# A quarter of the edge gates made in the second attention phase, and a quarter of the attention weighing given to VectorE

## Chip, cores and metric

One of the cores of a Trainium2 chip runs the whole program. The time is that of one execution on the device, in microseconds (us). Engines are named as in the profile: PE is TensorE (PEld its weight loads), DVE VectorE, ACT ScalarE, POOL GpSimd, SP SyncE, which here only starts DMAs.

## What is computed

12500 nodes with 256 features, 200000 edges sorted by their target `dst`, 64 attributes per edge. Two graph layers, each behind a layer norm and a relu, each added to the features:

```python
h = jnp.maximum(_layernorm(x, axis=-1), 0.0)
# layer 0: two attention layers (W1, al1, ar1, then W2, al2, ar2 with residual)
feat = (h @ W).reshape(N, H, D)                      # H = 4 heads of D = 64
e = jax.nn.leaky_relu(el[src] + er[dst], NEG_SLOPE)  # el = sum(feat * al), er = sum(feat * ar)
ex = jnp.exp(e - segment_max(e, dst)[dst])
a = ex / segment_sum(ex, dst)[dst]
rst = segment_sum(feat[src] * a, dst)
...
# layer 1: messages
gate = jax.nn.sigmoid(jax.nn.silu(rbf @ W1 + b1) @ W2 + b2)   # rbf: the edge attributes
msg = gate * h[src]
aggr = jax.ops.segment_sum(msg, dst, num_segments=h.shape[0])
upd = jax.nn.silu(jnp.concatenate([h, aggr], axis=-1) @ U1 + c1) @ U2 + c2
```

The gate depends on the edge attributes and weights alone, and on nothing that the attention layers compute.

## The kernel before

All steps run as phases in one program, with a barrier of semaphores between them: setup, project 1 (products with W1), attention 1, project 2, attention 2, renew (residual, layer norm), messages, finish. Attention 1 lies at about 521 to 2790 us of the trace, attention 2 at 3075 to 5320, messages at 5599 to 8650.

Each of the three long phases goes through the edges in *visits*: 128 edges that go to one tile of 128 target nodes. There are 104 iterations (NI) of 16 visits (U). The order of instructions on each engine is written by hand; engines wait for each other by counted semaphores, and buffers of an iteration are doubled.

**Attention** (`attend`, L848 to L1160, called once per layer). POOL gathers the rows of the 128 source nodes of a visit by an indirect DMA (L957), into the buffer of the iteration after next, and holds for the sums that free it (every second visit). ACT multiplies each of the 4 heads of a row by its weight in place (*weighing*, L1039: four copies with a scale per visit). PE multiplies a one-hot matrix (`hot`, 128 edges by 128 targets, made by DVE at L1054) with the weighed rows (*sums*, L1004), into one of four PSUM banks, and DVE adds that to the accumulator of the target tile (*add*, L1132 for visit 0, L1136 for the others).

Between the visits of iteration i the engines *prepare* the weights of iteration i + 1, step by step: PE transposes the source terms (`elT`, L976, when all 16 gathers have landed); DVE makes two running maxima along the edges (L1071, L1072) and their ends (L1073, L1074); PE L987; DVE carries maxima over visits (L1078 to L1083); PE brings the target terms (L982) and start values (L990); DVE makes the maxima again with these (L1093 to L1097); PE turns them back (L993, L994); DVE takes the difference (`high` L1101 to `diff` L1107); ACT's Exp makes the weights (L1028, L1029). PE at L997 and DVE at L1111 to L1119 make a factor `keep` for visit 0. Which visit a step follows is set by `after` in PE's and DVE's blocks: PE's steps follow sums 5, 6, 7, 9, 11 and 15, DVE's follow adds 0, 4, 5, 6, 8, 10, 12 and 14, and the one-hot matrices adds 1, 2, 3 and 13. At the beginning of an iteration DVE loads 16 tile numbers into registers.

**Messages** (`pass_messages`, L1313 to L1580). A *quad* is 4 visits; the iteration has 4. PE turns the attributes of a quad (*turn*, L1418), DVE copies them from PSUM (`rbfT`, L1521), PE multiplies by W1 (*first*, L1428), ACT applies silu (L1481), PE multiplies by W2 in two halves c with the bias as a product of its own (*second*, L1441 and L1443), ACT applies tanh (L1488; sigmoid is taken from it), DVE multiplies gate and gathered rows (*weigh*, L1529), PE sums (L1451), DVE adds (L1547). first runs two quads ahead and second one quad ahead of the sums. POOL gathers (L1398), SP loads 16 blocks of attributes per iteration.

Of the kernel before, what the change touches and what calls it, by code (L numbers as in the profile page):

```python
# [13 lines left out]
P = 128  # L14
F = 256
# [7 lines left out]
G4 = 4  # L23
BIG = 1.0e30
# [25 lines left out]
class LoopLinked:  # L50
# [5 lines left out]
    def run(self, ins):  # L56
        self.n += 1
        assert self.n <= self.per
        ins.then_inc(self.sem, 1)
        self.eng.wait_ge(self.sem, self.turn * self.per + self.n)  # L60

# [785 lines left out]
def attend(nc, S, K, M, er3, acc, layer, attr=None):  # L847
# [7 lines left out]
    with ExitStack() as ctx:  # L855
# [11 lines left out]
        tile_r = sb("tile_r", [1, S.V], I32)  # L867
# [25 lines left out]
        psR = ps("psR", [P, 512])  # L893
        psS = ps("psS", [P, 512])
# [10 lines left out]
        ready = sem("ready")  # L905
        passed_pe, passed_pool = sem("passed_pe"), sem("passed_pool")
        CREDIT = BANKS
        block = phase_block(nc, ctx, sem)

        def el_of(p):  # L910

            return G[:, p, :, :].rearrange("p u (h d) -> p (u h) d", d=HW)[:, :, D]

        @block.sync
        def _(sp):
# [11 lines left out]
            sp.dma_start(tile_r[:, :], M.tile.rearrange("(o n) -> o n", o=1)).then_inc(tiles_up, 16)  # L927
            tables(0, 0)
            tables(1, 1)
            with sp.Fori(0, NI // 2) as j:  # L930
                for p in range(2):
# [5 lines left out]
                    tables(i + 2, p)  # L937
                    if attr is not None:
# [5 lines left out]
            sp.wait_ge(tiles_up, 16)  # L944
            for p in range(2):
                sp.wait_ge(tables_up[p], (NI // 2 + 1) * 16 * TABLES)
                sp.wait_ge(index_up[p], (NI // 2 + 1) * 16)
# [20 lines left out]
        def _(pe):  # L968
# [31 lines left out]
            def sums(i, p, u):  # L1000
                pe.wait_ge(weighed, i * U + u + 1)

# [3 lines left out]
            pe.wait_ge(tiles_up, 16)  # L1006
            pe.wait_ge(ready, 1)
            for _ in prepare(0, 0, 0):
                pass

            after = {5, 6, 7, 9, 11, 15}
            with pe.Fori(0, NI // 2) as j:
                for p in range(2):
# [3 lines left out]
                    for u in range(U):  # L1017
                        sums(i, p, u)
                        if u in after:
                            next(steps, None)  # L1020
# [4 lines left out]
        def _(act):  # L1025
# [4 lines left out]

            weights(0, 0)
            with act.Fori(0, NI // 2) as j:
                for p in range(2):
                    i = j * 2 + p
                    act.wait_ge(weights_up, i + 1)
                    for u in range(U):
# [4 lines left out]
                        if u == U - 1:  # L1041
# [3 lines left out]
        def _(dve):  # L1045
# [76 lines left out]

            def add(i, p, u):
# [14 lines left out]

            dve.memset(apart[:, :, P:P + 1], 0.0)
# [4 lines left out]
            dve.wait_ge(tiles_up, 16)  # L1144
# [167 lines left out]
def pass_messages(nc, S, K, M, attr, W1_d, b1_d, W2_d, b2_d, acc):  # L1312
# [5 lines left out]
    Q = 4  # L1318
    with ExitStack() as ctx:
# [5 lines left out]
        rbf = sb("rbf", [P, 2, U, NR])  # L1325
# [25 lines left out]
        CREDIT = 4  # L1351
        block = phase_block(nc, ctx, sem)

        @block.sync
        def _(sp):
            regs = [sp.alloc_register(f"sp_block{u}") for u in range(U)]
# [11 lines left out]
            def tables(i, p):  # L1368
                sp.dma_start(index[:, p, :], M.src_col[:, bass.ds(i * U, U)]).then_inc(index_up[p], 16)
                sp.dma_start(local_c[:, p, :], M.local_col[:, bass.ds(i * U, U)]).then_inc(tables_up[p], 16)  # L1370
                sp.load(regs, block_r[0:1, bass.ds(i * U, U)])
                for u in range(U):
# [5 lines left out]
            with sp.Fori(0, NI // 2) as j:  # L1378
                for p in range(2):
# [4 lines left out]
                    sp.wait_ge(turned, i * (U // Q) + U // Q)  # L1384
                    tables(i + 2, p)
            for p in range(2):
                sp.wait_ge(tables_up[p], (NI // 2 + 1) * 16 * (U + 1))
# [21 lines left out]
        def _(pe):  # L1409
            def turn(q, p, s, j):  # L1410

                if s == 0:
                    hold(pe, tables_up[p], j * (16 * (U + 1)) + 16 * (U + 1), passed_pe)
                if not (isinstance(q, int) and q == 0):
                    pe.wait_ge(rbfT_up, q)
                for k in range(2):
                    both = rbf[:, p, s * Q + 2 * k:s * Q + 2 * k + 2, :].rearrange("p v r -> p (v r)")
# [3 lines left out]
            def first(q):  # L1421
                pe.wait_ge(rbfT_up, q + 1)
                if not (isinstance(q, int) and q == 0):
# [417 lines left out]
```

## Time and profile before

| | |
|---|---|
| three runs | 9014.81, 9005.1, 9012.79 us; median 9012.79 |
| profiled execution | 9013.89 us, its span 9012.2 us |
| iterations of attention 1, attention 2, messages | 104 each |
| busy over the span | PE 77%, DVE 63%, ACT 54%, POOL 58% |

The rows below are from the trace of the profiled execution. In windows, an engine's busy time is followed by its number of instructions, and PEclk is the granted TensorE clock as a share of 2.4 GHz. In waits, the idle time of the engine ahead of a line is put down to the instruction that released it. Matmuls overlap: a next one can start before the one ahead has ended, so starts are a better measure than durations.

### The profile page before, as it was taken

Reading aid. Unit: us, or ns where it says so; the run is one execution under the profiler, and the core shown is the slowest. Engines: PE = TensorE matmul, PEld = TensorE weight load, DVE = VectorE, ACT = ScalarE, POOL = GpSimd, SP = SyncE. Lnnn points to the kernel's source line nnn. Section 1 sums busy time; section 2 is a strip of 40 time slices with the busy share of each in tenths; the row PEclk is TensorE's granted clock in tenths of the full one; section 3 lists DMA queues with packets and bytes.
Section 4 is the critical chain, followed back from the end, with each engine's and each line's share of the span. In section 5 each row is a group of like instructions: output and inputs, shape, how many; then the busy total and the mean of one; then the engine's idle time right before and its main releaser. Section 6 shows DMA issues by size and latency. Waiting matters only on the chain. (4 is left out here: it accounts for less than half of the span.)

```text
span 9012.2 us, 168073 instructions
## 1 busy us (share of the span) xinstructions
PE 6943.0 (77%) x31426; PEld 4860.8 (54%) x31427; DVE 5661.9 (63%) x16641; ACT 4835.1 (54%) x17083; POOL 5209.3 (58%) x5301
## 2 busy tenths in 40 slices
PE   0557777777776477778777740999999999999989
PEld 0434444444444344444444420777777777777778
DVE  4357777777776577777777777555555555555533
ACT  0347777777774277777777764333333333333322
POOL 1057777777774377777777742555555555555520
PEclk8766666677767767766777665999999999999999
DMA  3235555555553344444444455333333333333333
GB/s 57 94 111 146 150 146 151 147 150 147 151 146 119 108 130 129 130 128 130 130 130 127 130 149 175 89 93 92 91 90 91 94 91 92 91 90 92 94 99 111
DMA packets 752416, 1061.75 MB, mean 118 GB/s; under 512 B 451804, under 2 KB 540938, under 8 KB 750682
## 3 DMA queue, kind: packets, MB, share of 16 engines
q0 software_dynamic: 266736, 753.44, 29.9%
q1 hardware_dynamic: 485562, 307.90, 12.5%
q14 instruction: 28, 0.23, 0.0%
q8 instruction: 10, 0.16, 0.0%
q10 hardware_dynamic: 80, 0.02, 0.0%
HBM read 976.45 MB, written 137.16 MB: 124 GB/s over the span
## 5 line engine op out<-in xcount | busy, mean ns | idle before, releaser
L957 POOL DMA_INDIRECT attend_G<-table,attend_index x3392 | 3391.3, 1000 | 1167.1 <-issue 862.5
L1004 PE MATMUL attend_psP<-attend_G,attend_hot 128*128 128x260 f32 x6656 | 2824.9, 557 | 554.9 <-DVE all_acc L1136 176.4
L1039 ACT ACTIVATE attend_G<-attend_G 128x64 f32<-128x64 f32 x13312 | 3199.9, 334 | 6.8
L1398 POOL DMA_INDIRECT messages_G<-h,messages_index x1696 | 1663.5, 981 | 1390.7 <-PE messages_psP L1451 1013.7
L1004 PEld LDWEIGHTS attend_psP<-attend_G,attend_hot 128*128 128x128 f32 x6656 | 1535.1, 262 | 1166.3 <-ACT attend_G L1039 708.7
L1443 PE MATMUL messages_psG<-messages_W,messages_hidden 128*128 128x256 f32 x6672 | 1673.6, 380 | 0.0
L1136 DVE TENSOR_TENSOR all_acc<-all_acc,attend_psP 128x260 f32 x3120 | 1313.2, 421 | 191.5 <-DVE all_acc L1136 54.0
L1443 PEld LDWEIGHTS messages_psG<-messages_W,messages_hidden 128*128 128x128 f32 x6672 | 1145.0, 192 | 188.4 <-issue 0.3
L1529 DVE SCALAR_TENSOR_TENSOR messages_G<-messages_gate,messages_G 128x512 f32<-128x512 f32 x834 | 583.2, 699 | 939.4 <-ACT messages_gate L1488 939.4
L1488 ACT ACTIVATE messages_gate<-messages_psG 128x512 f32<-128x512 f32 x834 | 498.0, 597 | 1223.5 <-PE messages_psG L1443 1221.0
L1481 ACT ACTIVATE messages_hidden<-messages_psH,messages_b 128x256 f32<-128x256 f32 x1672 | 654.7, 474 | 627.4 <-PE messages_psH L1428 627.4
L1547 DVE TENSOR_TENSOR all_acc<-all_acc,messages_psP 128x256 f32 x1664 | 697.6, 419 | 296.3 <-DVE messages_G L1529 176.7
L1451 PE MATMUL messages_psP<-messages_G,messages_hot 128*128 128x256 f32 x3328 | 854.5, 380 | 0.0
L1028 ACT ACTIVATE attend_shrink<-attend_old 1x4 f32<-1x4 f32 x210 | 42.9, 204 | 1252.9 <-DVE attend_diff L1107 1252.9
L1451 PEld LDWEIGHTS messages_psP<-messages_G,messages_hot 128*128 128x128 f32 x3328 | 634.1, 191 | 84.1
L1054 DVE TENSOR_TENSOR attend_hot<-all_col,attend_local_c 128x512 f32<-128x512 f32 x840 | 576.0, 686 | 0.0
L1428 PE MATMUL messages_psH<-messages_rbfT,messages_W 64*128 64x256 f32 x3344 | 475.8, 403 | 88.9 <-DVE messages_rbfT L1521 88.9
L976 PE MATMUL attend_psA<-all_ident,attend_G 128*64 128x128 f32 x210 | 83.4, 397 | 515.9 <-DMA attend_G<-table,attend_index 513.3
L1441 PE MATMUL messages_psG<-messages_b_wide,messages_ones_wide 128*128 128x256 bf16 x1668 | 459.8, 276 | 2.4 <-ACT messages_hidden L1481 2.4
L1428 PEld LDWEIGHTS messages_psH<-messages_rbfT,messages_W 64*128 64x128 f32 x3344 | 290.8, 187 | 251.7 <-issue 213.9
L1418 PE MATMUL messages_psX<-all_ident,messages_rbf 128*128 128x128 f32 x836 | 160.3, 274 | 303.3 <-DMA messages_rbf<-attr 303.3
L976 PEld LDWEIGHTS attend_psA<-all_ident,attend_G 128*64 128x64 f32 x210 | 30.2, 144 | 616.1 <-issue 616.1
(221 smaller groups left out, 6510.9 us busy)
## 6 DMA issues: line engine op xcount, KB each, us to landing
attend_local_b<-local_row SPq DMA_DIRECT2D x212, 512.0 KB
attend_G<-table,attend_index POOLq DMA_INDIRECT x3392
messages_rbf<-attr SPq DMA_DIRECT2D x1696, 32.0 KB
attr<-in_edge_attr_dram SPq DMA_DIRECT2D x104, 480.0 KB
messages_G<-h,messages_index POOLq DMA_INDIRECT x1696
table<-project_row POOLq DMA_DIRECT2D x48, 520.0 KB, 3.5
h<-project_h POOLq DMA_DIRECT2D x24, 512.0 KB, 3.2
renew_hin<-h SPq DMA_DIRECT2D x24, 512.0 KB, 3.8
```

Of the source, the lines that this page charges most:

```text
L957: pool.indirect_dma_start(G[:, p, u, :], None, M.table, bass.IndirectOffsetOnAxis(index[:, p, u:u + 1], 0))\
L1004: pe.matmul(psP[:, u % BANKS, 0:ROW], hot[:, p, u, :], G[:, p, u, :], start=True, stop=True).then_inc(summed, 1)
L1039: ins = act.activation(row, row, ACT.Copy, scale=G[:, p, u, h * HW + D:h * HW + HW])
L1054: dve.tensor_tensor(hot[:, p, part, :], K.col[:, :].unsqueeze(1).broadcast_to([P, U // 4, P]), local_c[:, p, part].unsqueeze(2).broadcast_ ...
L1136: ins = dve.tensor_tensor(s, s, psP[:, u % BANKS, 0:ROW], ALU.add)
L1398: pool.indirect_dma_start(G[:, p, u, :], None, M.h3, bass.IndirectOffsetOnAxis(index[:, p, u:u + 1], 0))\
L1428: mm = pe.matmul(psH[:, n, m * 2 * P:(m + 1) * 2 * P], W1[rows, m * P:m * P + P], rbfT[rows, :], start=True, stop=True)
L1443: mm = pe.matmul(out, hidden[:, s % 2, m, e:e + P], W2[:, m, :], start=False, stop=(m == 1))
L1451: pe.matmul(psP[:, c, k, :], hot[:, p, s * Q + v, :], G[:, p, s * Q + v, :], start=True, stop=True).then_inc(summed, 1)
L1481: ins = act.activation(hidden[:, s, m, n * 2 * P:(n + 1) * 2 * P], psH[:, n, m * 2 * P:(m + 1) * 2 * P], ACT.Silu, bias=b1[:, m:m + 1])
L1529: dve.scalar_tensor_tensor(G[:, p, u:u + 2, :], gate[:, c, :, :], 1.0, G[:, p, u:u + 2, :], ALU.add, ALU.mult)\
L1547: dve.tensor_tensor(a, a, psP[:, c, v % 2, :], ALU.add).then_inc(added, 1)
```

## The change

1. Attention 2 also makes the gates of the first quad of each iteration, for the messages phase, and stores them in a table `M.gates` in DRAM (512 KB per iteration). SP loads 4 blocks of attributes and stores the gates; PE has turn after sums 0, first after sums 3, second after sums 8 and 10; DVE the copy after add 1; ACT silus after weighing visit 6, tanh after visits 10 and 11.
2. In both attention phases ACT weighs visits 0 to 11, and DVE visits 12 to 15, in pairs, after adds 7 and 9. Three PSUM banks of the preparation become one.
3. In messages the first quad (s = 0) takes its gates from the table, by one DMA per iteration; PE, ACT and DVE compute three quads. In s = 2 PE has no turn and first, in s = 3 no second, and ACT does both tanh of the last quad ahead of the next silus.

```diff
@@ attend @@
-        top_p, old_p, keep_p = psR[:, 0:R], psR[0:1, P:P + R], psS[:, 0:2 * H]
+        top_p, old_p, keep_p = psE[:, 3 * R:4 * R], psE[0:1, 4 * R:5 * R], psE[:, 5 * R:5 * R + 2 * H]
...
+        OWN = U - U // 4
+        PAIR = 2
...
                     tables(i + 2, p)
+                    if gates is not None:
+                        sp.wait_ge(gate_turned, i + 1)
+                        attributes(i + 2, p)
+                        sp.wait_ge(gates_up, 2 * i + 4)
+                        sp.dma_start(M.gates[bass.ds(i * P, P), :], gate[:, p, :, :].rearrange("p v f -> p (v f)"))\
+                            .then_inc(gate_stored[p], 16)
...
             def sums(i, p, u):
-                pe.wait_ge(weighed, i * U + u + 1)
+                if u < OWN:
+                    pe.wait_ge(weighed, i * OWN + u + 1)
+                else:
+                    pe.wait_ge(weighed_dve, i * ((U - OWN) // PAIR) + ((u - OWN) // PAIR + 1))
...
+            def gate_turn(i, p, j):
+                hold(pe, rbf_up[p], j * (16 * QUAD) + 16 * QUAD, passed_gate)
+                pe.wait_ge(gates_up, 2 * i + 2)
+                for k in range(2):
+                    both = rbf[:, p, 2 * k:2 * k + 2, :].rearrange("p v r -> p (v r)")
+                    mm = pe.transpose(psH[:, 0, k * P:k * P + P], both, K.ident[:, :])
+                mm.then_inc(gate_turned, 1)
+            def gate_first(i):
+                pe.wait_ge(gate_rbfT_up, i + 1)
...
+            def gate_second(i, c):
+                if c == 0:
+                    pe.wait_ge(gate_hidden_up, 2 * i + 2)
...
                         sums(i, p, u)
+                        if gates is not None:
+                            if u == 0:
+                                gate_turn(i, p, j)
+                            if u == 3:
+                                gate_first(i)
+                            if u in (8, 10):
+                                gate_second(i, (u - 8) // 2)
                         if u in after:
...
                     act.wait_ge(weights_up, i + 1)
-                    for u in range(U):
+                    for u in range(OWN):
...
                         ins.then_inc(weighed, 1)
-                        if u == U - 1:
+                        if gates is not None:
+                            if u == 6:
+                                silus(i)
+                            if u >= OWN - 2:
+                                tanh(i, p, j, u - (OWN - 2))
+                        if u == OWN - 1:
                             weights(i + 1, 1 - p)
...
+            def gate_copy(i):
+                dve.wait_ge(gate_turned, i + 1)
+                dve.tensor_copy(rbfT[:, :], psH[:, 0, 0:2 * P]).then_inc(gate_rbfT_up, 1)
+            def weigh(i, p, u):
+                if u == OWN:
+                    dve.wait_ge(weights_up, i + 1)
+                rows = heads_of(p, u, PAIR)
+                dve.tensor_tensor(rows[:, :, 0:D], rows[:, :, 0:D], rows[:, :, D:HW].broadcast_to([P, PAIR * H, D]), ALU.mult)\
+                    .then_inc(weighed_dve, 1)
...
+            weigh_after = {7: OWN, 9: OWN + PAIR}
...
                         add(i, p, u)
+                        if gates is not None and u == 1:
+                            gate_copy(i)
+                        if u in weigh_after:
+                            weigh(i, p, weigh_after[u])
@@ pass_messages @@
+                sp.dma_start(early[:, p, :, :].rearrange("p v f -> p (v f)"), M.gates[bass.ds(i * P, P), :]).then_inc(tables_up[p], 16)
...
+                        n1, n2 = computed(j, p, s + 1), computed(j, p, s + 2)
+                        if n2:
+                            turn(n2.number, n2.p, n2.s, n2.j)
+                        if n1:
+                            second(n1.number, 0, n1.slot)
                         pe.wait_ge(hot_up, q + 1)
                         sums(q, p, s, 0)
+                        if n2:
+                            first(n2.number)
+                        if n1:
+                            second(n1.number, 1, n1.slot)
                         sums(q, p, s, 1)
...
+            def quad(n, slot, last):
+                gates(n, 0)
+                if last:
+                    gates(n, 1)
+                silus(n + 1, 1 - slot)
+                if not last:
+                    gates(n, 1)
...
+                if n is None:
+                    values = early[:, p, 2 * c:2 * c + 2, :]
```

`computed` gives None for a quad with s = 0, and else the running number of a computed quad. At the beginning of attention 2, DVE also prepares the bias of second as the messages phase does.

## Rows read from the trace of the kernel before

**Rows 1.** Windows: us, busy us (x instructions) per engine, PEclk, DMA share, GB/s.

```profile
700.00:2700.00 2000.00, 1500.90 (x5297) 899.20 (x5295) 1456.29 (x5198) 1467.78 (x6134) 1471.64 (x1489) 0.70 0.53 149
...
3200.00:5200.00 2000.00, 1542.44 (x5446) 929.29 (x5446) 1495.77 (x5345) 1510.69 (x6313) 1506.69 (x1529) 0.70 0.47 129
...
5800.00:8600.00 2800.00, 2735.46 (x14782) 2143.26 (x14781) 1530.42 (x3112) 1073.67 (x2334) 1525.51 (x1554) 1.00 0.35 92
```

**Rows 2.** Waits, attention 2 (3200:5200): engine line <- releaser: us, times, longest.

```profile
ACT attend_shrink L1028 <- DVE attend_diff L1107: 486.2, 95, 6.9
...
PE attend_psA L976 <- DMA attend_G<-table,attend_index: 148.3, 94, 3.8
```

**Rows 3.** Lines, attention 2: line engine op xcount | busy, mean ns | idle before.

```profile
L957 POOL DMA_INDIRECT attend_G<-table,attend_index x1529 | 1508.4, 987 | 493.6 <-issue 387.1 <-PE attend_psP L1004 106.2 <-DMA attend_index<-src_col 0.3
...
L1054 DVE TENSOR_TENSOR attend_hot<-all_col,attend_local_c 128x512 f32<-128x512 f32 x383 | 262.8, 686 | 0.0
```

**Rows 4.** Timeline of PE, attention 2: start, us, what [idle before <- releaser].

```profile
4014.90 2.45 PE L1004 MATMUL attend_psP<-attend_G,attend_hot 128*128 128x260 f32 x8
...
4018.82 0.68 PE L1004 MATMUL attend_psP<-attend_G,attend_hot 128*128 128x260 f32 x2 [1.47 <-DVE all_acc L1132]
...
4021.86 0.41 PE L976 MATMUL attend_psA<-all_ident,attend_G 128*64 128x128 f32 x1 [0.83 <-DMA attend_G<-table,attend_index]
...
4031.06 3.83 PE L1004 MATMUL attend_psP<-attend_G,attend_hot 128*128 128x260 f32 x8
```

**Rows 5.** Timeline of DVE, attention 2, the same iteration.

```profile
4017.82 0.86 DVE L1132 SCALAR_TENSOR_TENSOR all_acc<-all_acc,attend_keep,attend_psP 128x65 f32 x4 [1.63 <-PE attend_psP L1004]
...
4031.34 0.22 DVE L1101 TENSOR_TENSOR attend_high<-attend_psR,attend_er 128x64 f32<-128x64 f32 x1
...
4037.76 0.86 DVE L1132 SCALAR_TENSOR_TENSOR all_acc<-all_acc,attend_keep,attend_psP 128x65 f32 x4 [1.13 <-PE attend_psP L1004]
```

**Rows 6.** Windows of one microsecond, attention 2.

```profile
4018.00:4019.00 1.00, 0.18 (x1) 0.21 (x2) 1.00 (x5) 1.00 (x6) 0.69 (x2) 1.00 0.95 363
...
4025.00:4026.00 1.00, 1.00 (x5) 0.23 (x4) 0.00 (x0) 1.00 (x5) 0.94 (x1) 0.50 0.44 125
```

**Rows 7.** Waits, messages phase (5800:8600).

```profile
PE messages_psH L1428 <- DVE messages_rbfT L1521: 64.5, 97, 0.9
```

**Rows 8.** Timeline of PE, messages phase, one quad.

```profile
7013.05 1.13 PE L1428 MATMUL messages_psH<-messages_rbfT,messages_W 64*128 64x256 f32 x8
...
7017.16 0.27 PE L1441 MATMUL messages_psG<-messages_b_wide,messages_ones_wide 128*128 128x256 bf16 x1
...
7019.11 1.03 PE L1451 MATMUL messages_psP<-messages_G,messages_hot 128*128 128x256 f32 x4
...
7020.06 1.13 PE L1428 MATMUL messages_psH<-messages_rbfT,messages_W 64*128 64x256 f32 x8
```

**Rows 9.** Timeline of DVE, messages phase.

```profile
7018.12 0.98 DVE L1547 TENSOR_TENSOR all_acc<-all_acc,messages_psP 128x256 f32 x2 [0.52 <-DVE messages_G L1529]
...
7019.02 0.42 DVE L1521 COPY messages_rbfT<-messages_psX 128x256 f32<-128x256 f32 x1
```

**Rows 10.** Timeline of ACT, messages phase.

```profile
7014.21 1.56 ACT L1481 ACTIVATE messages_hidden<-messages_psH,messages_b 128x256 f32<-128x256 f32 x4 [1.33 <-PE messages_psH L1428]
...
7016.28 0.60 ACT L1488 ACTIVATE messages_gate<-messages_psG 128x512 f32<-128x512 f32 x1 [0.50 <-PE messages_psG L1443]
```

**Rows 11.** Timeline of PE, beginning of the messages phase.

```profile
5636.55 2.08 PE L1428 MATMUL messages_psH<-messages_rbfT,messages_W 64*128 64x256 f32 x8 [20.23 <-DVE messages_rbfT L1521]
...
5641.81 1.91 PE L1443 MATMUL messages_psG<-messages_W,messages_hidden 128*128 128x256 f32 x4
...
5647.24 1.03 PE L1443 MATMUL messages_psG<-messages_W,messages_hidden 128*128 128x256 f32 x4
```

**Rows 12.** Timeline of ACT, end of the renew phase.

```profile
5573.24 1.28 ACT L1223 ACT_TABLE_LOAD   x1
...
5574.64 0.63 ACT L1223 ACTIVATE renew_low<-renew_low 128x512 f32<-128x512 f32 x1
```

More of the change, by code:

```diff
@@ L23 @@
 G4 = 4
+QUAD = 4
 BIG = 1.0e30
@@ L904, in attend @@
              "summed", "added", "dve_linked"))
-        ready = sem("ready")
+        ready, weighed_dve = sem("ready"), sem("weighed_dve")
         passed_pe, passed_pool = sem("passed_pe"), sem("passed_pool")
+        if gates is not None:
+            rbf = sb("rbf", [P, 2, QUAD, NR])
+            rbfT = sb("rbfT", [P, 2 * P])
+            hidden = sb("hidden", [P, 2, QUAD * P])
+            gate = sb("gate", [P, 2, QUAD, F])
+            V1 = sb("V1", [P, F])
+            V2 = sb("V2", [P, 2, F])
+            b1 = sb("b1", [P, 2])
+            b2 = sb("b2", [3, F])
+            b2_3 = sb("b2_3", [3, F], BF16)
+            b2_wide = sb("b2_wide", [P, F], BF16)
+            ones_wide = sb("ones_wide", [P, P], BF16)
+            part = sb("part", [3, F], BF16)
+            rest = hot[0:3, 0, 0:4, :].rearrange("p (a b) c -> p a (b c)", a=2)
+            psH = ps("psH", [P, 2, 512])
+            (gate_weights_up, gate_turned, gate_rbfT_up, gate_hidden_in, gate_hidden_up, gate_in, gates_up, bias_linked,
+             passed_gate) = (sem(n) for n in (
+                 "gate_weights_up", "gate_turned", "gate_rbfT_up", "gate_hidden_in", "gate_hidden_up", "gate_in", "gates_up",
+                 "bias_linked", "passed_gate"))
+            rbf_up = [sem(f"rbf_up{p}") for p in range(2)]
+            gate_stored = [sem(f"gate_stored{p}") for p in range(2)]
         CREDIT = BANKS
+        OWN = U - U // 4
+        PAIR = 2
         block = phase_block(nc, ctx, sem)
@@ L1029, in weights, with silus, tanh @@
                 act.activation(el_of(p), diff[:, :], ACT.Exp).then_inc(weights_up, 1)
+            def silus(i):
+                for n in range(2):
+                    act.wait_ge(gate_hidden_in, 2 * i + n + 1)
+                    for m in range(2):
+                        ins = act.activation(hidden[:, m, n * 2 * P:(n + 1) * 2 * P], psH[:, n, m * 2 * P:(m + 1) * 2 * P],
+                                             ACT.Silu, bias=b1[:, m:m + 1])
+                    ins.then_inc(gate_hidden_up, 1)
+            def tanh(i, p, j, c):
+                if c == 0:
+                    act.wait_ge(gate_stored[p], j * 16 + 16)
+                act.wait_ge(gate_in, 2 * i + c + 1)
+                act.activation(gate[:, p, 2 * c:2 * c + 2, :].rearrange("p v f -> p (v f)"), psH[:, c, :], ACT.Tanh, scale=0.5)\
+                    .then_inc(gates_up, 1)
+            if gates is not None:
+                act.wait_ge(gate_weights_up, 80)
+                act.sem_inc(gates_up, 2)
+                for p in range(2):
+                    act.sem_inc(gate_stored[p], 16)
             weights(0, 0)
@@ L1137, in add @@
                 ins.then_inc(added, 1)
+            if gates is not None:
+                bias = Linked(dve, bias_linked)
+                dve.wait_ge(gate_weights_up, 80)
+                split_bias(dve, bias, K, b2_3, b2, part, rest)
+                dve.memset(ones_wide[:, :], 1.0)
+                bias.run(dve.memset(b2_wide[:, :], 0.0))
+                bias.run(dve.tensor_copy(b2_wide[0:3, :], b2_3[:, :]))
             dve.memset(apart[:, :, P:P + 1], 0.0)
@@ L1497, in _ @@
             silus(0, 0)
-            with act.Fori(0, NI * (U // Q) // 2) as pair:
-                for s in range(2):
-                    quad(pair * 2 + s, s)
-            quad(NI * (U // Q), 0)
+            with act.Fori(0, NI // 2) as j:
+                for k in range(2 * OWN):
+                    quad(j * (2 * OWN) + k, k % 2, k % OWN == OWN - 1)
         @block.vector
```

172 lines of the change are left out of this document (109 added, 63 removed).

## The prediction, made before the changed kernel was run

> **What bounds the kernel now.** I read the windows of the three long phases first, then the waits and lines of the second attention phase, one iteration (16 visits of 128 edges) of it on PE's and DVE's timelines, and last the same views of the messages phase. No engine is busy over 77% in the attention windows, and PE's clock is 0.70 there against 1.00 in messages, where PE is busy 2735.46 of 2800 us [rows 1]. So messages is bound by PE, and attention is a ring of engines that wait for each other. Iterations are counted by their once-per-iteration rows: 95 waits of L1028 in 2000 us give about 20.95 us in attention 2 [rows 2]; 1489 gathers at 16 each give 21.5 us in attention 1, and 97 waits of L1428 in 2800 us give 28.8 in messages [rows 1, 7].
>
> Two things set attention's 20.95. The first is POOL: a gather is 0.987 us, and 387.1 us of issue over 1271 of them adds 0.30 [rows 3], so 16 take about 20.5; elT, the transposition at L976 that opens the preparation, waits for its last landing 148.3 us in 94 iterations, 1.6 each [rows 2]. The second is the ring DVE, PE, DVE: elT 4021.86, high (L1101) 4031.34, the first add of the next iteration 4037.76 [rows 4, 5], 9.5 and 6.4 us. From that add to elT the same rows have 4021.86 less 4017.82 = 4.0 us, of which 0.83 waits for the landing. So the ring without landings is 19.1 to 19.4 us, and the two limits lie near each other. ACT is no limit: it waits 486.2 us for diff, 5.1 per iteration [rows 2].
>
> PE's clock is part of this ring. At 4018 it is still 1.00 while PE is busy 0.18 of that microsecond; at 4025 it is 0.50, that is 1.2 GHz [rows 6]. The stretch from 4017.3 to 4021.9, where the sums of visits 4 and 5 wait for adds 0 and 1 behind DVE's register load, is the sparse one [rows 4, 5]; after it four visits of sums take 3.83 us, before it 2.45 [rows 4].
>
> **Messages: what goes.** A quad (4 visits) takes 7020.06 - 7013.05 = 7.01 us on PE at full clock: second 1.95 twice (one from 7017.16 to 7019.11), sums 0.95 (7019.11 to 7020.06) and about as much again [rows 8]; the 1.2 or 1.3 that are left are first, some 1.05 (its busy 1.13 overlaps the next), and the transposition, some 0.2. Four quads make 28.05, and 64.5 us in 97 waits of first for the copy add 0.66 [rows 7]; the sum 28.7 is the measured 28.8. Without one quad's transposition, first and second (5.15) the iteration is 22.9. New waits come in, since two quads now follow each other with no gate work to hide DVE and ACT. In s=3 first waits for the copy of the next iteration's rbfT, which stands behind weigh (0.69, the shape of L1054 in [rows 3]), two adds (0.98) and ends after its own 0.42 [rows 9]: from the end of sums(2,1) that is about 2.6 us, PE has 1.2 us of work (transposition 0.2, sums 0.95), so 1.4 are open. Then second of quad 1 wants the silus (1.56, [rows 10]), half hidden behind sums(3,1) and the transposition: 0.7 open. 22.9 + 1.4 + 0.7 = 24.9 or 25.0; I take 24.94. 28.80 - 24.94 = 3.86, times 104 = -401 us, and -4 for a prologue that computes one quad less at low clock (second there took two halves of 1.91, [rows 11]). Bounds: no wait at all gives 22.9, -615; two more waits of the size of the silus's give -330. POOL at 20 us per iteration and DVE at 15.8 (1530.42 / 97, [rows 1]) stay below.
>
> **Attention: DVE weighs four visits.** Two multiplications of 128x512 at 0.69 us, the price of the same shape at L1054 [rows 3], stand after adds 7 and 9, between the carry and high, where DVE is on the ring: 1.4 us more, and 4 of 16 visits' copies off ACT. The ring becomes 20.8 in attention 1, where POOL's landing sets 21.5 now; two limits closer to each other cost a little, so +15 us. Bounds: -30 (sums 12 to 15 no longer wait for ACT and POOL's hold goes sooner) and +145 (all 1.4 shows, 104 times). The merged PSUM bank and the list load are costed at nothing: the writes into it come one after another in PE's order already.
>
> **Attention 2: what the gates add.** On PE, in its order: the transposition (0.2) after sums 0, first after sums 3, second after sums 8 and 10. On DVE a copy of 0.42 after add 1 [rows 9]; first waits for it, and sums 4 and 5, elT and all later steps stand behind first on PE. On ACT 1.56 of silus, twice 0.60 of tanh [rows 10] and two table loads of 1.28 [rows 12]: 5.3 us, against 3.9 us of copies saved and 5.1 idle [rows 2]. On SP four rbf loads and a store of 512 KB, with a wait for the second tanh, behind which the next index load stands; it was due only when the preparation ends, about as late, so nothing. DMA share was 0.47 here; attention 1 with its copies of the attributes works at 0.53 with an iteration 0.56 longer [rows 1], so at most 58 us, which the longer ring hides.
>
> I walk one iteration from the first add, t = 0. All at full clock: copy ends 2.75, first 2.85 to 3.9, sums 4 and 5 to 4.9, elT; ends 7.2; second(0) to 9.9, start 10.4; spread, top, add 9, weigh, add 10 end 13.7 on DVE, while second(1) lets top's transposition end at 13.8; high 14.0; from high to the next add 6.4 as now, and the period is 20.5, lifted by POOL to about 21.3. With PE at 1.2 GHz first takes 2.08 and second 3.9 [rows 11], a visit's sums 0.96 [rows 4].
>
> Which clock? The gap stays: from the end of sums 3 to first PE has nothing for some 3 us, and in a like gap the clock fell [rows 4, 6]. I take it to fall. It then comes back somewhere in dense work. If with first and sums 4 and 5, elT is at 6.3 and the period 21.3 + 1.4 = 22.7. If only within second(0), then elT 6.85, ends 10.55, second(0) 11.8 to 14.5, start 15.7, second(1) ends 18.2, high 19.2, next add 25.6. At the beginning of messages it had come back by 5647.24, after a first at 5636.55 and a second from 5641.6 on [rows 11]; this speaks for dense gate work as what ends it, and not for one of the two places. I take the middle, 24.1: 3.15 x 104 = +328 us. Prologue and last stores +3.
>
> Sum: 9013.9 (the profiled execution; its span is 9012.2, the median 9012.8) - 405 + 328 + 15 + 3 = 8955. The decision is between two terms of nearly the same size: attention 2 may grow by 3.9 us per iteration, to 24.85, before all is given back.
>
> **A price that row and skill tell apart.** In renew a load takes 1.28 us and the next instruction begins 1.40 after the load's start [rows 12]. The Trainium skill (ScalarE: Activation LUTs, What ACT_TABLE_LOAD costs) puts a switch at about 2.66 us, with a drain; the row shows no such drain. By that page the sum would be rival C's. By the row ACT has 1510.69 / 95.5 - 3.9 + 5.3 = 17.2 us of work in the iteration [rows 1], and the load ahead of Exp ends about when diff is ready.
>
> **Rivals.**
> A, the clock stays high in attention 2, since first now shortens the sparse stretch: 21.3 us, 9013.9 - 405 + 36 + 18 = 8663. Against it: 3 us of gap are left.
> B, slower: PE stays at 1.2 GHz through both seconds. Then start is at 16.7, second(1) ends 21.5, and the ring is bound by PE from elT on: 26 to 29 us, which gives 9150 to 9460. It decides from 24.85 us. For it: PE's sums were still slow at 4031 to 4035, though the clock had fallen by 4025 and PE was hardly idle in between [rows 4, 6]. Against it: second is denser than sums.
> C, a switch of tables costs ACT about twice the 1.28 us: Exp comes some 1.2 us later, the first weighed visit and the first add with it: +125, 9080. The Trainium skill's page named above is what makes this a case; by its figure ACT has an estimated 20 us per iteration. Against it: the 0.12 us behind the load [rows 12].
> D, slower too: the multiplications aren't free in attention 1, because they slow the gathers or the ring is already the limit in most iterations; 21.5 becomes 22.9, +145 instead of 15, 9085.
> That the change doesn't do what it says would be messages at 26 or more for other waits; that is in the bounds of its term.
>
> **How the numbers follow.** Forecast 0.47 (its own range 8808 to 9110, from 22.7 and 25.6), A 0.15, B 0.15, C 0.08, D 0.15. A measurement of this kernel tells some 0.2% (18 us) from no change. Of the forecast's range 0.29 lies below 8996, 0.06 around, 0.12 above 9031; A adds 0.15 faster, B 0.15 slower, C 0.02, 0.02 and 0.04, D 0.03, 0.02 and 0.10. Faster 0.49, same 0.10, slower 0.41. The range 8730 to 9230 leaves out most of A and the upper half of B.
>
> **What would show it.** Messages: an iteration of 24.9 us, one wait of about 1.4 us of first for the copy and one of 0.7 for the silus. Attention 2: iterations of 22.7 to 25.6, the wait of elT for a landing gone, POOL waiting for sums instead, a fall of the clock ahead of first and its return no later than in second(0); two table loads per iteration. Attention 1: 21.5 to 21.8. The forecast is wrong if attention 2 is outside 22.5 to 26, or if attention 1 moves by more than 0.5 us per iteration.

## The result, and the profile after

The changed kernel takes 8641.6 us (median of 4 runs, 8634.18 to 8652.52) against 9011.83; the ratio is 0.9594, with a 95% interval of 0.9582 to 0.9606. That is faster, as forecast, but by 370 us and not by some 59, and 8641.6 lies below the range. The profiled execution took 8637.02 us, its span is 8635.0.

The windows after (columns as in [rows 1]):

```profile
700.00:2650.00 1950.00, 1549.85 (x5294) 907.33 (x5295) 1544.48 (x5384) 1113.34 (x4648) 1452.49 (x1489) 0.70 0.53 152
3200.00:5200.00 2000.00, 1631.78 (x7992) 1087.97 (x7991) 1579.74 (x5420) 1585.39 (x5327) 1481.00 (x1471) 0.89 0.55 154
5800.00:8200.00 2400.00, 2233.29 (x11794) 1729.34 (x11793) 1465.05 (x3000) 800.69 (x1742) 1631.58 (x1547) 1.00 0.44 122
```

POOL's instructions are the gathers, 16 per iteration, so each row gives the iteration: 1950 x 16 / 1489 = 20.95 us in attention 1 (21.5 before), 2000 x 16 / 1471 = 21.75 in attention 2 (20.9), 2400 x 16 / 1547 = 24.8 in messages (28.8). Below, means of single iterations stand, from the starts of elT, and in messages of the gathers: 20.99, 21.79 and 24.83, against 21.53, 20.96 and 28.80 before. From first gather to first gather, attention 1 with project 2 went from 2554.5 to 2499.8 us, attention 2 with renew from 2527.4 to 2622.5, and messages with finish from 3406.5 to 2993.2: -55, +95 and -413; the rest (-4) is ahead of attention 1.

Messages first, the waits of 5800:8200 (against [rows 7]) and PE's timeline where two quads follow each other without gate work:

```profile
PE messages_psH L1596 <- DVE messages_rbfT L1691: 123.6, 97, 1.3
...
PE messages_psG L1609 <- ACT messages_hidden L1649: 43.1, 97, 0.4
```

```profile
7015.88 0.38 PE L1586 MATMUL messages_psX<-all_ident,messages_rbf 128*128 128x128 f32 x2
7016.10 1.03 PE L1619 MATMUL messages_psP<-messages_G,messages_hot 128*128 128x256 f32 x4
7018.40 1.13 PE L1596 MATMUL messages_psH<-messages_rbfT,messages_W 64*128 64x256 f32 x8 [1.27 <-DVE messages_rbfT L1691]
7019.47 1.13 PE L1619 MATMUL messages_psP<-messages_G,messages_hot 128*128 128x256 f32 x4
7020.43 0.38 PE L1586 MATMUL messages_psX<-all_ident,messages_rbf 128*128 128x128 f32 x2
7021.26 0.28 PE L1609 MATMUL messages_psG<-messages_b_wide,messages_ones_wide 128*128 128x256 bf16 x1 [0.45 <-ACT messages_hidden L1649]
```

Both waits are there, 1.27 and 0.45 us, where 1.4 and 0.7 were forecast.

Attention 2, PE's timeline from sums 3 to second(0) (against [rows 4]), and four windows of one microsecond from the same iteration (against [rows 6]):

```profile
4020.61 0.70 PE L1071 MATMUL attend_psP<-attend_G,attend_hot 128*128 128x260 f32 x2 [0.26 <-ACT attend_G L1164]
4023.63 1.19 PE L1086 MATMUL attend_psH<-attend_rbfT,attend_V 64*128 64x256 f32 x8 [2.31 <-DVE attend_rbfT L1255]
4024.74 2.10 PE L1071 MATMUL attend_psP<-attend_G,attend_hot 128*128 128x260 f32 x4
4026.64 0.42 PE L1041 MATMUL attend_psA<-all_ident,attend_G 128*64 128x128 f32 x1
...
4027.72 0.60 PE L1047 MATMUL attend_psE<-all_er,attend_hotT 128*128 x16
...
4029.73 1.03 PE L1099 MATMUL attend_psH<-attend_V,attend_hidden 128*128 128x256 f32 x4
```

```profile
4022.00:4023.00 1.00, 0.00 (x0) 0.00 (x0) 0.85 (x4) 1.00 (x5) 1.00 (x1) 1.00 0.87 293
...
4025.00:4026.00 1.00, 1.00 (x3) 0.80 (x4) 1.00 (x3) 1.00 (x4) 0.71 (x1) 0.50 0.46 92
...
4027.00:4028.00 1.00, 1.00 (x12) 0.61 (x11) 0.83 (x3) 1.00 (x6) 0.69 (x2) 0.50 0.33 104
...
4029.00:4030.00 1.00, 1.00 (x7) 0.76 (x8) 0.74 (x6) 1.00 (x6) 0.94 (x1) 1.00 0.46 125
```

The gap is there, 2.31 us of it put down to the copy. The clock falls behind it, to 1.2 GHz, and is back before second(0), half of which takes 1.03 us, where at low clock it takes 1.91 [rows 11]. In the iteration of the kernel before, the windows have 0.50 from 4022 on and still at 4034. elT is no longer behind a landing but behind first and sums 4 and 5: it starts 3.0 us after first.

### The profile page after: what moved, and what is told of

Its sections match the earlier page's. It is cut to its first block and busy times, and to the rows that moved or that the text cites. A ratio compares the mean times of both kernels' runs of the same rounds, so it can differ in the third digit from the quotient of the medians.

```text
span 8635.0 us, 165030 instructions
## 1 busy us (share of the span) xinstructions
PE 6635.2 (77%) x31396; PEld 4652.1 (54%) x31397; DVE 5864.4 (68%) x17070; ACT 4302.4 (50%) x13957; POOL 5352.8 (62%) x5301
## 5 line engine op out<-in xcount | busy, mean ns | idle before, releaser
L1071 PE MATMUL attend_psP<-attend_G,attend_hot 128*128 128x260 f32 x6656 | 2614.0, 513 | 347.7 <-DVE all_acc L1278 116.9
L1164 ACT ACTIVATE attend_G<-attend_G 128x64 f32<-128x64 f32 x9984 | 2427.2, 336 | 6.8
L1071 PEld LDWEIGHTS attend_psP<-attend_G,attend_hot 128*128 128x128 f32 x6656 | 1383.3, 239 | 968.7 <-DVE all_acc L1278 416.7
L1611 PE MATMUL messages_psG<-messages_W,messages_hidden 128*128 128x256 f32 x4992 | 1252.3, 380 | 0.0
L1611 PEld LDWEIGHTS messages_psG<-messages_W,messages_hidden 128*128 128x128 f32 x4992 | 855.4, 191 | 163.8 <-issue 0.3
L1703 DVE SCALAR_TENSOR_TENSOR messages_G<-messages_gate,messages_G 128x512 f32<-128x512 f32 x624 | 431.8, 692 | 636.2 <-ACT messages_gate L1656 635.5
L1649 ACT ACTIVATE messages_hidden<-messages_psH,messages_b 128x256 f32<-128x256 f32 x1252 | 490.2, 474 | 666.2 <-PE messages_psH L1596 666.2
L1099 PE MATMUL attend_psH<-attend_V,attend_hidden 128*128 128x256 f32 x1664 | 425.8, 386 | 0.0
L1086 PE MATMUL attend_psH<-attend_rbfT,attend_V 64*128 64x256 f32 x832 | 181.6, 577 | 269.2 <-DVE attend_rbfT L1255 229.9
L1274 DVE SCALAR_TENSOR_TENSOR all_acc<-all_acc,attend_keep,attend_psP 128x65 f32 x832 | 178.4, 277 | 288.0 <-PE attend_psP L1071 288.0
```

Source lines behind the costliest of these rows:

```text
L1071: pe.matmul(psP[:, u % BANKS, 0:ROW], hot[:, p, u, :], G[:, p, u, :], start=True, stop=True).then_inc(summed, 1)
L1164: ins = act.activation(row, row, ACT.Copy, scale=G[:, p, u, h * HW + D:h * HW + HW])
L1611: mm = pe.matmul(out, hidden[:, slot, m, e:e + P], W2[:, m, :], start=False, stop=(m == 1))
L1649: ins = act.activation(hidden[:, s, m, n * 2 * P:(n + 1) * 2 * P], psH[:, n, m * 2 * P:(m + 1) * 2 * P], ACT.Silu, bias=b1[:, m:m + 1])
L1703: dve.scalar_tensor_tensor(G[:, p, u:u + 2, :], values, 1.0, G[:, p, u:u + 2, :], ALU.add, ALU.mult)\
```

## Experiments

Each kernel was run once, beside one run of the kernel before on the same chip; only the last has more runs. Times are given as the difference to that run of the kernel before; the changed kernel's is -370. Nine runs of the kernel before on one chip lie between 8998.5 and 9022.3 us, so a difference of some 25 us between two single runs tells little, and I go by the iterations (means over some 80 to 95 of them in the trace).

**The two parts of the change apart.** DVE's weighing alone: attend as changed but called without `gates`, messages as before.

```diff
-        attend(nc, S, K, M, er3, acc, 2, gates=(V1, b1, V2, b2))
+        attend(nc, S, K, M, er3, acc, 2)
...
```

> Part 2 of the change alone: DVE weighs visits 12 to 15 in both attention phases, no gates are made early, and messages is the kernel before's. Both theories take the shorter iteration of attention 1 (21.53 to 20.99 us) to come from the weighing. Theory ACT (freed of 4 visits, ACT lets the last sums and with them POOL's holds go sooner): attention 2 gains too, from 20.96 to about 20.5. Theory DMA (DVE's 1.4 us shift SP's burst of tables and attribute copies against the last gathers, which then land sooner): only attention 1, which copies the attributes, gains; attention 2 stays at 20.9 to 21.3. Messages 28.8. Time by ACT 8908, by DMA 8955 to 8995 us.

And the gates alone, with all weighing on ACT:

```diff
-        OWN = U - U // 4
+        OWN = U
...
-            weigh_after = {7: OWN, 9: OWN + PAIR}
+            weigh_after = {}
```

> Parts 1 and 3 alone: ACT weighs all 16 visits again. If the weighing is what shortened attention 1, its iteration goes back to 21.5 us; if the merged PSUM bank or the lists did it, it stays at 21.0. In attention 2 ACT then has 15.8 us of copies and weights and 5.3 of gate work and table loads, 21.1 in all, with waits for PE between them: I expect 23 us there (21.79 with the change), so 8642 + 56 + 125 = 8820 us. If ACT has slack enough, 22 and 8720.

Weighing alone gave -49.9 us: attention 1 at 21.04, attention 2 unmoved at 20.96. That is as theory DMA has it. Gates alone gave -24.1 (8980 us, where I expected 8820): attention 1 back at 21.44, attention 2 at 24.75, 1.75 more than I expected. Its timelines of DVE (the end of the preparation) and ACT:

```profile
4013.17 0.20 DVE L1237 TENSOR_TENSOR attend_diff<-attend_low,attend_high 128x64 f32<-128x64 f32 x1
```

```profile
4011.45 0.60 ACT L1148 ACTIVATE attend_gate<-attend_psH 128x512 f32<-128x512 f32 x1 [1.64 <-PE attend_psH L1099]
4011.95 3.92 ACT L1164 ACTIVATE attend_G<-attend_G 128x64 f32<-128x64 f32 x16
4015.88 1.28 ACT L1133 ACT_TABLE_LOAD   x1
4017.18 0.20 ACT L1133 ACTIVATE attend_shrink<-attend_old 1x4 f32<-1x4 f32 x1
```

diff is ready at 4013.4, but ACT still copies visits 12 to 15 until 4015.9 and then loads a table: Exp is 3.8 us late, and with it all of the next iteration. The parts alone give 50 and 24 us, together 370: the four visits that DVE weighs make the room on ACT in which the gates fit.

**Attention 1: why it got shorter.** The change without DVE's two multiplications:

```diff
-                if u < OWN:
-                    pe.wait_ge(weighed, i * OWN + u + 1)
-                else:
-                    pe.wait_ge(weighed_dve, i * ((U - OWN) // PAIR) + ((u - OWN) // PAIR + 1))
+                pe.wait_ge(weighed, i * OWN + min(u, OWN - 1) + 1)
...
-            weigh_after = {7: OWN, 9: OWN + PAIR}
+            weigh_after = {}
```

> The change without DVE's two multiplications: the rows of visits 12 to 15 are summed without their weights, by nobody's work. This parts what ACT is freed of from what DVE has more. Theory ACT: attention 1 stays at 21.0 us or goes to 20.6, as DVE has 1.4 us less on its ring. Theory DMA: without DVE's delay the landings are late again, and attention 1 goes back to about 21.5. Attention 2: 21.79 less up to 1.4 if DVE's ring sets it, 21.0; time by ACT 8520 to 8560, by DMA 8620.

And the kernel before with SP's burst later, and nothing else:

```diff
                     sp.wait_ge(shrunk_up, i + 1)
+                    sp.wait_ge(keep_up, i + 1)
```

> The kernel before with one wait more on SP: the burst of tables and attribute copies goes out when keep is ready (about 0.5 us later in the iteration), and DVE's and ACT's work is as before. Theory DMA says that the burst's place against the last gathers is what cost attention 1 its half microsecond: the landing behind the last gather falls from 3.4 us towards 2.7, the iteration from 21.53 to 21.0, and the time to about 8955 us; attention 2 stays at 20.96. Rival: DVE's multiplications shift DVE's own work off the gathers (two-input operations slow those beside them); then the iteration stays at 21.5 and the time at 9005 to 9015.

Without the multiplications attention 1 went back to 21.44, as by theory DMA (-326.5 in all). Attention 2 gained nothing, 21.81, where I expected 21.0. Its waits say why, first in the changed kernel, then without the multiplications:

```profile
DVE attend_high L1231 <- PE attend_psE L1059: 39.8, 92, 0.6
```

```profile
DVE attend_high L1228 <- PE attend_psE L1059: 76.2, 92, 0.9
```

In each of the 92 iterations high waits for PE, which turns top behind second(1); with less work DVE only waits 0.4 us longer. In attention 1 high has no such wait; there it is PE that waits for DVE:

```profile
PE attend_psE L1058 <- DVE attend_top L1227: 83.2, 93, 1.7
```

With the late burst attention 1 was 20.99, -51.6 us, with DVE's and ACT's instructions as before; attention 2 stayed at 21.02. So the gain does not need the multiplications, and the rival falls. The two waits of attention 1 (700:2600), first of the kernel before, then of the one with the late burst:

```profile
PE attend_psA L976 <- DMA attend_G<-table,attend_index: 191.2, 83, 4.0
...
POOL attend_G L957 <- PE attend_psP L1004: 139.9, 290, 4.8
```

```profile
PE attend_psA L977 <- DMA attend_G<-table,attend_index: 142.8, 90, 4.9
...
POOL attend_G L958 <- PE attend_psP L1005: 107.0, 231, 3.9
```

The last thing in SP's burst is the attribute copy, a DMA that moves edge attributes from the input to `attr` in DRAM. One iteration of the kernel before, then one with the late burst, each with the iteration's last gather:

```profile
1593.33 1.38 POOL L957 DMA_INDIRECT attend_G<-table,attend_index  x1 [0.30 <-issue]
1593.44 0.56 SPq L940 DMA_DIRECT2D attr<-in_edge_attr_dram  x1
```

```profile
1637.01 0.95 POOL L958 DMA_INDIRECT attend_G<-table,attend_index  x1 [0.30 <-issue]
1638.48 0.57 SPq L941 DMA_DIRECT2D attr<-in_edge_attr_dram  x1
```

Means over attention 1 (700:2600), from the traces; the landing is counted from the end of the last gather's instruction:

| kernel | attribute copy starts, against the last gather's start | last gather lands | iteration |
|---|---|---|---|
| before | 0.2 us ahead | 3.3 us | 21.53 |
| changed | 0.7 behind | 2.7 | 20.99 |
| without the multiplications | 0.2 ahead | 3.1 | 21.44 |
| before, late burst | 1.1 behind | 2.7 | 20.99 |

So the added work helped by being late: it put back the one-hot matrices and `shrunk`, for which SP waits. What of the burst delays the landings (its tables, its attribute copy, their descriptors) was not tried. In attention 2, whose burst has no attribute copy, the same wait put it back by 1.5 us and gained nothing, which points at the copy without showing it.

**Table loads.** tanh in the place of silu in attention 2:

```diff
-                                             ACT.Silu, bias=b1[:, m:m + 1])
+                                             ACT.Tanh, bias=b1[:, m:m + 1])
```

> The change with tanh in the place of silu in attention 2 alone, so that the gates of the first quads come out wrong and ACT needs no table load there. If the loads are covered, as I costed them, attention 2 stays at 21.8 us per iteration and the time at 8630 to 8642. If they are on the path, up to 2 x 1.28 us per iteration come back: 20.7 (POOL's pace), 8530.

Attention 2 stayed at 21.80, the difference was -367.4: the loads are covered. ACT's timeline of the changed kernel shows them:

```profile
4014.77 1.28 ACT L1133 ACT_TABLE_LOAD   x1
4016.11 0.20 ACT L1133 ACTIVATE attend_shrink<-attend_old 1x4 f32<-1x4 f32 x1
...
4023.36 1.28 ACT L1140 ACT_TABLE_LOAD   x1
4024.84 1.57 ACT L1140 ACTIVATE attend_hidden<-attend_psH,attend_b 128x256 f32<-128x256 f32 x4 [0.19 <-PE attend_psH L1086]
```

From the load to Exp it is 1.34 us. The Trainium skill (ScalarE: Activation LUTs, What ACT_TABLE_LOAD costs) puts a switch at about 2.66 us with its drain; that isn't seen here, and the measurement decides.

**The clock in attention 2.** first after sums 6:

```diff
-                            if u == 3:
+                            if u == 6:
                                 gate_first(i)
```

> The change with first after sums 6 instead of sums 3 in attention 2, nothing else. If what keeps the clock up is first's dense work at the end of the sparse stretch, ahead of sums 4 and 5, the clock now falls as in the kernel before, first and the steps up to second(0) run at 1.2 GHz, PEclk is about 0.75 instead of 0.89, and the iteration is 23.5 to 25 us: 8820 to 8980. If the clock hangs on the amount of PE work per iteration and not on its place, PEclk stays at 0.89, elT comes 1.1 us sooner and the iteration is 20.8 to 21.5: 8540 to 8610.

And the same with twelve products in the gap:

```diff
+                            if u == 3:
+                                for _ in range(12):
+                                    pe.matmul(psH[:, 1, 0:2 * P], K.ident[:, :], hot[:, p, 0:2, :], start=True, stop=True)
```

> The kernel with first after sums 6 (25.60 us per iteration, 9040 us), and behind sums 3 twelve products of 128x256 whose result nobody reads, some 2.6 us of PE work at full clock, in the gap where PE waits for add 0 and add 1. If the late first was slow because the clock falls in that gap, the clock now stays up, PEclk is near 1.00, and more work on PE makes the iteration shorter: 21 to 21.5 us, 8560 to 8620. If it was slow because first, behind elT, holds up the target terms and the ends, the added work can only cost: 25.6 to 26.5, 9040 to 9130.

The late first took 25.60 us per iteration (+35.9): slower, as expected by the clock, but beyond the 23.5 to 25 given for it, and with PEclk at 0.83 instead of 0.75. The second kernel refutes the reason: 27.31 (+191.4), longer than either of its outcomes. PE's timeline of that one:

```profile
4013.92 5.34 PE L1122 MATMUL attend_psH<-attend_hot,all_ident 128*128 128x256 f32 x24
...
4020.62 1.13 PE L1086 MATMUL attend_psH<-attend_rbfT,attend_V 64*128 64x256 f32 x8
4021.68 0.56 PE L1047 MATMUL attend_psE<-all_er,attend_hotT 128*128 x16
4024.42 1.23 PE L1071 MATMUL attend_psP<-attend_G,attend_hot 128*128 128x260 f32 x2 [2.18 <-ACT attend_G L1167]
```

The filler ran at full clock and took 5.3 us, twice what I had reckoned (two matmuls each), and sums 7 waits 2.18 us for ACT all the same. On ACT the silus stand ahead of weighing 7, and wait for first; with first after sums 6, sums 7 can only follow when first and silus are over. The wait is in the kernel without filler too (2.14 at 4025.78). So this pair measured a ring PE, ACT, PE that my edit made, and tells nothing of the clock.

Next the copy a step earlier, and two kernels that fill the gap with shorter filler: the changed one with five products ahead of first, and the one with the early copy with three small ones ahead of first and five behind sums 5.

```diff
-                        if gates is not None and u == 1:
+                        if gates is not None and u == 0:
                             gate_copy(i)
```

> The change with the copy of the attributes (rbfT) after add 0 instead of add 1, ahead of hotT and of the parts of through. first can then begin some 1.5 us after add 0's start instead of 2.8. If the ring through copy and first sets attention 2 (21.79 us), the iteration falls to POOL's pace, 20.7 to 21.0, and the sparse stretch is shorter, so PEclk rises from 0.89 to 0.95 or more: 8540 to 8570. If the landing of the last gather, 3.6 us behind its issue here, sets it, nothing is gained: 8630 to 8640.

```diff
+                            if u == 3:
+                                for _ in range(5):
+                                    pe.matmul(psH[:, 1, 0:2 * P], K.ident[:, :], hot[:, p, 0:2, :], start=True, stop=True)
                             if u == 3:
                                 gate_first(i)
```

> The change with five products of 128x256 that nobody reads (2.2 us at full clock) on PE between sums 3 and first in attention 2, in the gap in which PE waits for the copy. In the changed kernel an iteration takes 21.3 us where the clock is low for 3 to 4.5 us and 22.6 where it is low for 6 to 8. If that is cause and effect, the filled gap keeps the clock up, PEclk goes from 0.89 to 0.97 or more and the iteration to 20.5 to 21.0: 8530 to 8580. If the clock is only a sign of iterations that are long for another reason (a late landing), the iteration stays at 21.8 or gains the delay of first, up to 22.3: 8640 to 8690.

```diff
+                            if u == 3:
+                                for _ in range(3):
+                                    pe.matmul(psA[:, 3 * P:4 * P], K.ident[:, :], hot[:, p, 0, :], start=True, stop=True)
                             if u == 3:
                                 gate_first(i)
+                            if u == 5:
+                                for _ in range(5):
+                                    pe.matmul(psA[:, 3 * P:4 * P], K.ident[:, :], hot[:, p, 0, :], start=True, stop=True)
```

> The copy after add 0 (22.14 us per iteration, 8685 us) with small products that nobody reads, three ahead of first and five behind sums 5, 1.7 us in all. By the clock the early copy lost because PE then waits for the landing behind sums 5, and the clock falls there; with the wait filled its iterations all take the 20.7 us that those without a fall take: 8530 to 8560. If the landing itself is later with the early copy, filling helps nothing: 22.1 to 22.5, 8680 to 8720.

The early copy alone was slower than the change, 22.14 and -333.5 us, which neither of its outcomes had. In its PE timeline first is over early, and then PE waits for the landing:

```profile
4000.39 1.18 PE L1071 MATMUL attend_psP<-attend_G,attend_hot 128*128 128x260 f32 x4
4003.43 0.31 PE L1041 MATMUL attend_psA<-all_ident,attend_G 128*64 128x128 f32 x1 [1.87 <-DMA attend_G<-table,attend_index]
...
4008.72 1.91 PE L1099 MATMUL attend_psH<-attend_V,attend_hidden 128*128 128x256 f32 x4
```

The sparse stretch is still there, some 2 us further on, and here second(0) runs at low clock. With filler PEclk is 0.97 in both kernels. The early copy went to 21.39 (-423.4, 8600 us, between its two outcomes), the change itself to 21.94 (-364.7, 8659 us): its clock went up and its iterations did not get shorter, the outcome by which a low clock is only a sign, or the delay of first eats the gain. I sorted the iterations of attention 2 in each trace by how long the clock was low in them, from one first add to the next (mean period, number of iterations):

| kernel | low under 1 us | 3 to 4.5 us | 6 to 8 us |
|---|---|---|---|
| changed | 20.9 (1) | 21.31 (55) | 22.58 (33) |
| early copy | 20.73 (18) | 21.80 (37) | 23.75 (28) |
| filler in the gap | 21.19 (54) | 22.90 (26) | 25.34 (5) |
| early copy, filler | 20.82 (53) | 22.97 (25) | none |

In every kernel iterations with a longer low stretch are longer, by 1.1 to 2.4 us from column to column (0.4 for the one iteration at the left of the first row); in attention 1 of the changed kernel, where POOL sets the pace, the difference is smaller (means 20.66 at 8 to 11 us and 21.22 above, medians 20.66 and 20.73). What parts them better is where the low stretch lies. The same iterations, by whether second(0) ran wholly at 2.4 GHz:

| kernel | second(0) at 2.4 GHz | at 1.2 GHz in part or whole |
|---|---|---|
| changed | 21.61 (84) | 23.95 (7) |
| early copy | 20.63 (37) | 23.26 (53) |
| filler in the gap | 21.19 (59) | 23.36 (32) |
| early copy, filler | 20.81 (67) | 22.97 (25) |

A low stretch that reaches second(0) goes with 2.2 to 2.6 us more. One that is over before it goes with less: in the early copy the 37 take no longer than the 18 without any fall, in the changed kernel 21.3 to 22.2 us by its length. This is a sorting, and it does not exclude a common cause; that half of second takes 1.91 us at low clock and 1.03 at full [rows 11] makes the clock the likely one. The early copy moved the low stretch onto second(0) in 53 of 90 iterations, and its filler left it there in 25 of 92.

Filler in the gap of the change doesn't pay, and the trace shows two things that speak against it. The fall in the gap is gone, but in 32 of 91 iterations, not 7, the clock is low in second(0). And elT is 1.3 us sooner behind the first add (4.9 us after it, not 6.2), but the ends come 3.3 and not 2.3 us after elT, since the 16 products of L1047 then stretch over 1.9 us, as in this row (0.60 above; the means are 1.90 and 0.70, and 1.49 in the kernel before):

```profile
4021.76 1.92 PE L1047 MATMUL attend_psE<-all_er,attend_hotT 128*128 x16
```

What holds them I did not settle.

**Messages: the wait for the copy.** turn and copy of the next iteration's first computed quad go from s = 3 to s = 2, on PE and on DVE alike:

```diff
-                        if n2:
-                            turn(n2.number, n2.p, n2.s, n2.j)
+                        n3 = n2 if s < 2 else computed(j, p, 5) if s == 2 else None
+                        if n3:
+                            turn(n3.number, n3.p, n3.s, n3.j)
```

> The change with turn and copy of the next iteration's first computed quad moved from s = 3 to s = 2 in messages. By my account of the two waits, first no longer waits for the copy behind two adds, 1.27 us per iteration (123.6 us in 97 waits): the iteration goes from 24.83 to 23.6, the time from 8642 to 8515. If the silus or the tanh then come late in its place, half is kept: 24.2, 8580.

24.20 us per iteration, -448.1 in all: the smaller of the two gains expected, but not for its reason. From the waits of 5800:8100, and from PE's timeline, first in s = 3, where 1.27 us were waited, and the next one:

```profile
PE messages_psH L1596 <- DVE messages_rbfT L1692: 60.7, 95, 0.9
```

```profile
7011.91 1.14 PE L1596 MATMUL messages_psH<-messages_rbfT,messages_W 64*128 64x256 f32 x8
...
7018.18 1.13 PE L1596 MATMUL messages_psH<-messages_rbfT,messages_W 64*128 64x256 f32 x8 [0.42 <-DVE messages_rbfT L1692]
```

The wait in s = 3 is gone, but the next first, at the beginning of an iteration, now waits for its copy, 0.64 us on average (the kernel before has 0.66 per iteration [rows 7]). 1.27 - 0.64 = 0.63 is the gain. The silus did not come later: their wait is 0.36 us.

**Both gains together.**

> The two edits that gained, together: turn a quad earlier in messages (24.20 instead of 24.83 us per iteration) and in attention 2 the copy after add 0 with the small products that nobody reads (21.39 instead of 21.79). They lie in different phases, so they should add: 8642 - 66 - 41 = 8535 us, 0.947 of the kernel before. If attention 2's gain was one run's chance, 8576.

8546.52 us (median of 5 runs) against 9007.08 (9 runs), ratio 0.9486 (0.9473 to 0.9499): faster than the changed kernel too. Its iterations are 20.92, 21.50 and 24.21.

## Why the prediction was wrong, point by point

*Messages.* Forecast -405, measured -413 with finish; 24.94 against 24.83 per iteration. The account held: both waits are in their place, shorter by 0.4 us together than forecast (1.27 and 0.44), and the work beside them is 0.2 us longer. Its bound for two more waits was added wrongly: two of 0.7 us are 146 us, which makes -259 and not -330.

*Attention 1.* "Two limits closer to each other cost a little, so +15 us" failed, in sign and beyond its bounds of -30 and +145: -55, and 0.54 us per iteration, more than the 0.5 named as a sign of being wrong. That POOL's landing sets 21.53 was right. But I had taken the landing as fixed and asked only what DVE's 1.4 us do to the ring. They show there (high is 0.7 us later behind elT), and they also put back SP's burst, which brought the landing forward by 0.6 us.

*Attention 2, the weighing.* It costs nothing there (21.81 without, 21.79 with), as the walk had it: DVE done at 13.7 and PE's transposition at 13.8, so that high waits for PE with the multiplications and without. That it makes room on ACT was in the sum (3.9 us saved); gates without it cost 3 us more per iteration.

*Attention 2, the gates.* This is the step that put the time outside the range: "I take the middle, 24.1". Measured are 21.79, +95 us in place of +331, also outside the 22.5 to 26 named ahead. The clock does fall in the gap, as I took it, in 90 of the 91 iterations; but in 83 of them it was back before second(0). In the other 7 second(0) ran at low clock in part or whole, as in the late end of the walk, and these take 23.95 us on average and not 25.6. So the mean of two cases stood for something that is nearly always the one. And the early end had a slip of its own: 22.7 was 1.4 us added to 21.3, which held already a lift by POOL that a ring longer than POOL's pace does not get. The walk itself says 20.5 + 1.4 = 21.9, and its parts are what the trace has: from the first add to elT 6.3 (measured 6.2), from elT to high 9.1 (9.2), from high to the next add 6.4 (6.3). Of the 318 us between 8955 and the 8637 of the profiled execution, this term is 236 and attention 1 is 70. Why the clock comes back so early was not tried.

*Rivals.* A's time (8663) is within 22 us of the result by luck: its reason, a clock that stays up, is not what happened, as the clock fell in nearly every iteration. B and D are excluded by 21.79 and 20.99 us per iteration, C by the run without table loads (21.80). That the change is faster was forecast with 0.49 against 0.41 for slower, so little rested on the direction.

*Coming from 9013.9:* -413 - 55 + 95 - 4 = 8637, the profiled execution.

## What to carry to other kernels

Walk a ring of engines once for each state that you can't decide, add a lift by another limit only where that limit is the longer one, and don't put the middle of two walks in for a mechanism. When work is added to an engine, ask also which DMA burst its later steps set off, and whether that burst now comes at a better or a worse time for the transfers that set the pace. Before moving an instruction in a hand-written order, follow the in-order queues that wait for it on the other engines: a step one place too late can close a ring that wasn't there.

## What was not expected of the hardware

A burst of table loads and copies that starts some 1.3 us later against the last gather took 0.54 us from each iteration of attention 1, with DVE's and ACT's instructions as they were. And filler that keeps the clock at 2.4 GHz for nearly all of a phase (PEclk 0.97) was worth nothing in one order of the work (0.89 without it) and 0.75 us per iteration in another (0.91 without it).
